# Attention pass of a four-layer graph kernel: stages of a pair spread over more ticks, with deeper rings

### Which function is being tuned?

```
k_j = k[src] + e ;  v_j = v[src] + e ;  e = edge_attr @ We
logits = sum(q[dst] * k_j, axis=-1) / sqrt(16)          # per head
m = segment_max(logits, dst)
ex = exp(logits - m[dst])
agg = segment_sum(ex / segment_sum(ex, dst)[dst] * v_j, dst)
```

### What does the change do?

In the attention pass alone the lists of stages are reordered and the later stages of a pair come later. On DVE the maxima of pair i-1 stay in tick i, the differences move from pair i-1 to pair i-2, and the messages from pair i-1 to pair i-3; the sums on PE and their evacuation on ACT move along. PE transposes the logits of a pair at the end of its own tick. The row ring has 12 places, the equality matrices 10, the logits 3; the additional places lie in space that other passes use. The GAT passes keep their lists and ring sizes.

```diff
@@ -56,6 +56,9 @@
 NPR = NG // 2
 PB = 2 * GC
 RB = 8
+ROWS = {"attn": 12, "gat1": 8, "gat2": 8}
+FIRST_ROWS = 9
+SAMES = {"attn": 10, "gat1": 8, "gat2": 8}
 AHEAD = 2
 BEHIND = 7
 PIECES = NT // HI
...
@@ -301,12 +304,16 @@
                                                        **dict(zip(letters, dims)))
         wide_w = H2 * (D + 1)
-        row_b = place(0, P, RB, GC, 2 * D)
+        row_b = place(0, P, FIRST_ROWS, GC, 2 * D)
+        row_c = place(18020, P, ROWS["attn"] - FIRST_ROWS, GC, 2 * D)
         q_b = place(9700, P, UNROLL, GC, D)
         er_c = place(9700, P, CH, H2)
         same_f = place(11748, P, RB, GC, P)
         msg = place(15844, P, 4, GC * wide_w)
+        msg_a = place(15844, P, 4, GC * H1 * (C1 + 1))
+        same_c = [place(at, P, GC, P) for at in (21092, 23124)]
         o_b = place(22036, P, 2, GC * wide_w)
+        o_a = place(22036, P, 2, GC * H1 * (C1 + 1))
...
-        logit = sb("logit", [P, 2, PB * H1])
+        logit = sb("logit", [P, 3, PB * H1])
         dif = sb("dif", [P, 2, PB * H1])
...
+        LOGITS = {"attn": 3, "gat1": 2, "gat2": 2}
+
+        def rows_at(p, g):
+
+            s = g % ROWS[p]
+            return row_b[:, s, :, :] if s < FIRST_ROWS else row_c[:, s - FIRST_ROWS, :, :]
+
+        def same_at(p, g):
+
+            s = g % SAMES[p]
+            return same_f[:, s, :, :] if s < RB else same_c[s - RB]
+
+        def messages_of(p):
+
+            return msg_a if p == "attn" else msg
+
...
                         pool.wait_ge(rows_in.of(n), rows_in.at(p, n, 1))
-                        pool.wait_ge(msg_done.sem, msg_done.at(p, n, RB))
+                    if n >= ROWS[p]:
+                        pool.wait_ge(msg_done.sem, msg_done.at(p, n, ROWS[p]))
                     for k in range(GC):
                         at = n * GC + k
-                        g.indirect_dma_start(out=row_b[:, n % RB, k, 0:row_tab[p].shape[1]], out_offset=None,
+                        g.indirect_dma_start(out=rows_at(p, n)[:, k, 0:row_tab[p].shape[1]], out_offset=None,
                                              in_=row_tab[p],
                                              in_offset=bass.IndirectOffsetOnAxis(ap=src_i[:, at:at + 1], axis=0))\
                          .then_inc(rows_in.of(n), 16)
...
                 def same_f32(g):
                     act.wait_ge(same_in.of(g), same_in.at(p, g))
-                    if g >= RB:
-                        act.wait_ge(sum_done.sem, sum_done.at(p, g, RB))
-                    copy(same_f[:, g % RB, :, :], same_b[:, g % UNROLL, :, :]).then_inc(same_f_done.sem, 1)
+                    if g >= SAMES[p]:
+                        act.wait_ge(sum_done.sem, sum_done.at(p, g, SAMES[p]))
+                    copy(same_at(p, g), same_b[:, g % UNROLL, :, :]).then_inc(same_f_done.sem, 1)
...
                 if p == "attn":
-                    ticks([(evac, 2, -4), (keep_max, 1, -1), (attr_sb, 2, 2), (exps, 1, -1), (evac, 2, -3),
-                           (attr_sb, 2, 3), (same_f32, 2, 3), (same_f32, 2, 4), (store_ends, 2, -4), (store_ends, 2, -3)])
+                    ticks([(evac, 2, -7), (attr_sb, 2, 2), (same_f32, 2, 3), (evac, 2, -6), (attr_sb, 2, 3), (same_f32, 2, 4),
+                           (exps, 1, -2), (keep_max, 1, -1), (store_ends, 2, -7), (store_ends, 2, -6)])
                 else:
                     ticks([(evac, 2, -4), (keep_max, 1, -1), (exps, 1, -1), (evac, 2, -3),
                            (same_f32, 2, 3), (same_f32, 2, 4), (store_ends, 2, -4), (store_ends, 2, -3)])
...
                     pe.wait_ge(logit_done.sem, logit_done.at(p, 2 * i + 1))
                     if i >= 1:
                         pe.wait_ge(fwd_done.sem, fwd_done.at(p, i, 1))
-                    nc.tensor.transpose(bank(TURN_BANK[p])[0:kh, 0:P], logit[:, i % 2, 0:kh], ident[:, :])\
+                    nc.tensor.transpose(bank(TURN_BANK[p])[0:kh, 0:P], logit[:, i % LOGITS[p], 0:kh], ident[:, :])\
                         .then_inc(logit_t_done.sem, 1)
...
-                        i = mm(o, same_f[:, g % RB, k, :], msg[:, g % 4, k * W:(k + 1) * W], start=True, stop=True)
+                        i = mm(o, same_at(p, g)[:, k, :], messages_of(p)[:, g % 4, k * W:(k + 1) * W], start=True, stop=True)
                         if p == "gat1" and k == 1:
                             i.then_inc(half_sum.sem, 1)
                     i.then_inc(sum_done.sem, 1)
                 if p == "attn":
-                    ticks([(logit_t, 1, -1), (sums, 2, -4), (attr_t, 2, 2), (edge_terms, 2, 1), (dst_rows, 2, 1),
-                           (max_t, 1, -1), (sums, 2, -3), (attr_t, 2, 3), (edge_terms, 2, 2), (dst_rows, 2, 2)])
+                    ticks([(attr_t, 2, 2), (edge_terms, 2, 1), (dst_rows, 2, 1), (sums, 2, -6),
+                           (attr_t, 2, 3), (edge_terms, 2, 2), (dst_rows, 2, 2), (sums, 2, -5), (logit_t, 1, 0), (max_t, 1, -1)])
                 else:
                     ticks([(logit_t, 1, -1), (sums, 2, -4), (max_t, 1, -1), (sums, 2, -3)])
...
-                        dve.wait_ge(dif_done.sem, dif_done.at(p, i, 2))
-                    l = logit[:, i % 2, g % 2 * GC * heads:(g % 2 + 1) * GC * heads]
+                    if i >= LOGITS[p]:
+                        dve.wait_ge(logit_t_done.sem, logit_t_done.at(p, i, LOGITS[p]))
+                        dve.wait_ge(dif_done.sem, dif_done.at(p, i, LOGITS[p]))
+                    l = logit[:, i % LOGITS[p], g % 2 * GC * heads:(g % 2 + 1) * GC * heads]
                     if p == "attn":
                         v.reduce_sum(l, prod[:, :, :].rearrange("p k (h c) -> p (k h) c", h=heads), axis=AX_X)\
                             .then_inc(logit_done.sem, 1)
...
-                ticks([(maxima, 1, -1), (terms, 2, 0), (difs, 1, -1), (terms, 2, 1), (messages, 2, -2), (messages, 2, -1)])
+                if p == "attn":
+                    ticks([(terms, 2, 0), (messages, 2, -6), (terms, 2, 1), (messages, 2, -5), (difs, 1, -2), (maxima, 1, -1)])
+                else:
+                    ticks([(maxima, 1, -1), (terms, 2, 0), (difs, 1, -1), (terms, 2, 1), (messages, 2, -2), (messages, 2, -1)])
                 k0 = span_end(p) - SPAN_STEPS
```

More of the change, by code:

```diff
@@ L138, in ticks @@
 def ticks(stages):
-    for i in range(-2, NPR + 2):
+    for i in range(-2, NPR + 4):
         for what, per, off in stages:
@@ L1188, in store_ends @@
                     act.wait_ge(evac_done.sem, evac_done.at(p, g))
-                    act.dma_start(v_out[g], o_b[:, g % 2, 0:GC * W].rearrange("p (k c) -> p k c", k=GC))\
+                    act.dma_start(v_out[g], (o_a if p == "attn" else o_b)[:, g % 2, 0:GC * W].rearrange("p (k c) -> p k c", k=GC))\
                        .then_inc(ends_out.of(g), 16)
@@ L1206, in exps @@
                     s0 = i % 2 * 2
-                    o = msg[:, s0:s0 + 2, 0:GC * W].rearrange("p s (k c) -> p s k c", k=GC)[:, :, :, heads * nc_:W]
+                    o = messages_of(p)[:, s0:s0 + 2, 0:GC * W].rearrange("p s (k c) -> p s k c", k=GC)[:, :, :, heads * nc_:W]
                     if p != "attn":
@@ L1217, in same_f32 @@
                     act.wait_ge(same_in.of(g), same_in.at(p, g))
-                    if g >= RB:
-                        act.wait_ge(sum_done.sem, sum_done.at(p, g, RB))
-                    copy(same_f[:, g % RB, :, :], same_b[:, g % UNROLL, :, :]).then_inc(same_f_done.sem, 1)
+                    if g >= SAMES[p]:
+                        act.wait_ge(sum_done.sem, sum_done.at(p, g, SAMES[p]))
+                    copy(same_at(p, g), same_b[:, g % UNROLL, :, :]).then_inc(same_f_done.sem, 1)
                 def evac(g):
-                    o = o_b[:, g % 2, 0:GC * W].rearrange("p (k c) -> p k c", k=GC)
+                    o = (o_a if p == "attn" else o_b)[:, g % 2, 0:GC * W].rearrange("p (k c) -> p k c", k=GC)
                     if g >= 2:
@@ L1612, in dst_rows @@
                     for k in range(GC):
-                        i = mm(bank((3, 7)[g % 2])[:, k * D:(k + 1) * D], same_f[:, g % RB, k, :],
+                        i = mm(bank((3, 7)[g % 2])[:, k * D:(k + 1) * D], same_at(p, g)[:, k, :],
                                q_b[:, g % UNROLL, k, :], start=True, stop=True)
@@ L2260, in terms @@
                         dve.wait_ge(e_done.sem, e_done.at(p, g))
-                        kv = row_b[:, r, :, :].rearrange("p k (s c) -> p k s c", s=2)
+                        kv = rows_at(p, g).rearrange("p k (s c) -> p k s c", s=2)
                         tt(kv, kv, bc(bank((1, 6)[g % 2]).rearrange("p (k s c) -> p k s c", k=GC, s=1), [P, GC, 2, D]),
@@ L2264, in terms @@
                         dve.wait_ge(kve_done.sem, kve_done.at(p, g))
-                        tt(prod[:, :, :], row_b[:, r, :, 0:D], bank((3, 7)[g % 2]).rearrange("p (k c) -> p k c", k=GC),
+                        tt(prod[:, :, :], rows_at(p, g)[:, :, 0:D], bank((3, 7)[g % 2]).rearrange("p (k c) -> p k c", k=GC),
                            ALU.mult).then_inc(prod_done.sem, 1)
@@ L2269, in terms @@
```

(18 more changed lines are left out.)

### What does the profiler show before the change?

One profiled execution on the slowest core, in us unless ns is written; L12 is line 12 of the kernel. 1 busy time (PEld: TensorE's weight loads), 2 busy tenths in 40 slices (PEclk: granted clock), 3 DMA queues, 4 the chain that ended last, 5 costly groups with the idle time before them and its releaser, 6 DMA issues.

```text
span 2926.7 us, 33478 instructions
## 1 busy us (share of the span) xinstructions
PE 2165.8 (74%) x10859; PEld 1498.4 (51%) x10859; DVE 1423.8 (49%) x3094; ACT 963.7 (33%) x2148; POOL 1365.5 (47%) x1417
## 2 busy tenths in 40 slices
PE   5999999748988887555777776683444444499998
PEld 4666666527777776342333333352333333266666
DVE  8766555447777676644445444332222222621423
ACT  4422222233333333564444444242222222301202
POOL 3000000177777775367777775347777775300000
PEclk9777778878898898677888888695555555599999
DMA  9588854048999996116877877315566664465361
GB/s 207 161 284 274 299 193 163 19 137 248 259 266 263 265 261 196 39 33 186 249 234 234 254 234 220 92 28 131 130 131 135 132 133 108 137 205 184 117 202 39
DMA packets 518583, 517.97 MB, mean 177 GB/s; under 512 B 153344, under 2 KB 463763, under 8 KB 517227
## 3 DMA queue, kind: packets, MB, share of 16 engines
q1 hardware_dynamic: 310349, 267.63, 30.6%
q0 software_dynamic: 50528, 115.22, 16.4%
q10 hardware_dynamic: 157534, 132.98, 14.9%
HBM read 301.53 MB, written 227.32 MB: 181 GB/s over the span
## 4 chain that ended last, share of the span: by engine, by line
POOL 35%; PE 35%; issue 14%; DVE 9%; DMA 4%; ACT 2%; POOLq 0%; SPq 0%; ACTq 0%; DVEq 0%
POOL arena L1041 33%; PE ps L1570 10%; PE ps L1464 7%; PE ps L1474 7%; PE ps L1552 2%; PE ps L1646 2%; DMA arena<-t_gat,src_i 1%; DVE arena L1972 1%; PE ps L1832 1%; PE ps L1680 1%; DVE arena L2322 1%; DVE arena L2431 1%; ACT arena L1072 1%; PE ps L1822 1%; POOL starts_q L992 1%
## 5 line engine op out<-in xcount | busy, mean ns | idle before, releaser
L1072 ACT ACTIVATE arena<-ps 128x774 f32<-128x774 f32 (+8 forms) x689 | 492.8, 730 | 1257.6 <-PE ps L1646 627.8
L1041 POOL DMA_INDIRECT arena<-t_gat,src_i x784 | 741.4, 946 | 239.0 <-issue 233.2
L1646 PE MATMUL ps<-arena 128*128 128x136 f32 (+2 forms) x2352 | 683.8, 451 | 84.8 <-DVE arena L2322 72.2
L1646 PEld LDWEIGHTS ps<-arena 128*128 128x128 f32 x2352 | 458.7, 259 | 234.2 <-DVE arena L2322 106.3
L1041 POOL DMA_INDIRECT arena<-t_attn,src_i x392 | 382.8, 976 | 126.7 <-issue 114.3
L1621 PE MATMUL ps<-ident,logit 128*64 128x128 f32 (+2 forms) x147 | 48.2, 328 | 395.0 <-DVE logit L2283 325.9
L1570 PE MATMUL ps<-arena 128*128 128x384 bf16 x1850 | 308.2, 331 | 32.9 <-DVE rec L2478 30.5
L2270 DVE TENSOR_TENSOR z_b<-arena 128x12 f32<-128x12 f32 (+1 forms) x196 | 33.5, 171 | 577.0 <-DMA arena<-t_gat,src_i 569.8
L1570 PEld LDWEIGHTS ps<-arena 128*128 128x128 bf16 x1850 | 182.8, 99 | 158.1 <-issue 41.7
L1000 POOL TENSOR_TENSOR arena<-arena,r_L_gnn_gamma 128x512 f32<-128x512 f32 (+1 forms) x7 | 8.1, 1153 | 516.0 <-ACT arena L1282 515.9
L1621 PEld LDWEIGHTS ps<-ident,logit 128*64 128x64 f32 (+2 forms) x147 | 14.3, 97 | 436.5 <-DVE logit L2283 359.2
(11 more groups left out here) (321 smaller groups left out, 2744.0 us busy)
## 6 DMA issues: line engine op xcount, KB each, us to landing
ends_gat<-arena ACTq DMA_DIRECT2D x98, 774.0 KB
arena<-adj_hbm SPq DMA_DIRECT2D x90, 640.0 KB, 4.0
same_b<-same_hbm SPq DMA_DIRECT2D x294, 128.0 KB
adj_hbm<-arena SPq DMA_DIRECT2D x9, 3200.0 KB, 12.6
ends_attn<-arena ACTq DMA_DIRECT2D x98, 272.0 KB
ends_gat<-arena ACTq DMA_DIRECT2D x98, 258.0 KB
arena<-edst SPq DMA_DIRECT2D x98, 256.0 KB, 4.4
starts_q<-zrow SPq DMA_DIRECT2D x28, 896.0 KB, 6.9
```

Source lines behind the costliest of these rows:

```text
L1041: g.indirect_dma_start(out=row_b[:, n % RB, k, 0:row_tab[p].shape[1]], out_offset=None, in_=row_tab[p], in_offset=bass.IndirectOffsetOnAxi ...
L1072: return a.activation(o, i, ACT.Copy)
L1646: i = mm(o, same_f[:, g % RB, k, :], msg[:, g % 4, k * W:(k + 1) * W], start=True, stop=True)
```

### How long did it take before?

| | us |
|---|---|
| median of 3 runs | 2927.28 |
| lowest, highest | 2925.42, 2928.92 |
| profiled execution, its own time | 2928.3 |
| profiled execution, its span | 2926.7 |
| PE, DVE, ACT, POOL busy over the span | 2165.8, 1423.8, 963.7, 1365.5 |

### Faster or slower?

New time over old: 1.0039, so close to no change.

| | before | changed |
|---|---|---|
| median, us | 2928.4 (10 runs) | 2940.86 (9 runs) |
| lowest, highest | 2925.42, 2935.66 | 2937.22, 2943.83 |
| profiled execution, own time / span | 2928.3 / 2926.7 | 2934.06 / 2932.4 |

Slower by 0.39%: ratio 1.0039, interval [1.0029, 1.0049]. The time was predicted as 2930 us and as no change that counts; at 0.39% the second holds, and the time lies 2.9 us above the top of the stated range.

What follows compares the result with a forecast made beforehand. The prediction took GpSimd's issuing of the row gathers to bound the attention pass. It summed 2927.3 us, less 3 in full flow, plus 6 at the end, to 2930 us, range 2919 to 2938.

Steps and rivals of the forecast that it cites:

- the issuing of the gathers: GpSimd in the attention pass: each of 392 row gathers occupies it 976 ns, with about 300 ns more between two.
- the places in the longer rings: Rings of the attention pass: they only restore the slack that the later messages use up; no time of their own given.
- the end of the pass: Behind the last gather: six groups left to sum instead of four, 7.5 us, about 4 at the higher clock; entered as 6.
- the full flow: Stretch where gathers issue every 1.27 us: a gain of 0 to 5 us, entered in the sum as 3 us off.
- two more sums: Behind the last gather: two further groups to sum at 3.0 us each.
- the messages ahead of them: VectorE at the end of the pass: messages before the two added sums, some 1.5 us.
- the 4.4 us of waits for TensorE: GpSimd from 700 to 1150 us: its only waiting beyond the pause between issues, counted as possible gain.
- the first 60 us: Start of the gathers: 42 GpSimd instructions took 60 us against 53 at the later pace; a little gain expected.
- the hold of the gathers by the destination rows: TensorE, standing on the maxima at a tick's end, delays destination rows and so gathers; slower was given 0.26.
- the longer rings only restore the slack: Rings of the attention pass: added places make up for what the later messages use; no size given.
- The way to a faster time that the prediction named strongest: Gathers shorten when VectorE's successive messages are set apart: 0.03 us times 392, 12 us, giving 2919 us; faster 0.17.

### Why was the prediction wrong?

The prediction was no change that counts, 2930 us, in a range of 2919 to 2938 us; measured were 2940.86 us, 12.5 us over before. What it had right: the issuing of the gathers bounds the flow, the places in the longer rings are neutral (with the rings alone the kernel took 2928.55 us against 2928.0), and an added cost lies behind the last gather. Two terms of its sum failed: the end of the pass, put at 6 us, was 10.6 us longer in the trace; and the full flow, from which it took off 3 us, gave nothing back in the timed runs but lost some 5 us (12.5 in all, 7.3 with the late end alone, each known to some 3 us).

**The main cause: more work behind the last gather.** With the messages two ticks and the sums one tick later, more groups are still to be summed when nothing is left to gather. From the last landing to the end of the last sums it is 25.1 us in place of 14.6. With the old order up to pair 42 and the new one only for the last six pairs, the kernel took 7.3 us more than before (interval 4.7 to 10.0), with its end 10.6 us longer in the trace. The prediction counted two more sums, 6.0 us at the rate of before; that part was exact. It set the messages ahead of them at 1.5 us, which makes 7.5, and took 6 us because the sums might run at the higher clock, where it estimated 4; they ran at a granted clock of 0.50, as before. It missed 4.6 us in front of the six sums: a seventh group, 3.0 us, held because its messages stand behind the last `terms`, and a copy that starts 1.6 us late because it waits for a store issued just before. Both follow from the order of the lists, and could have been read there. With four places for the copies, the end behind the landing was 1.5 to 1.8 us shorter, the size of that wait.

**The second cause: gathers held in full flow.** The prediction gave the flow a gain of 0 to 5 us. From waits there was nothing to gain: the 4.4 us of waits for TensorE that it read between 700 and 1150 us are 14 waits of 0.3 us, which is the usual pause between two gathers, and what the gathers were held in the first 60 us beyond that pause was 7.1 us before and 7.1 and 7.3 us in the changed kernel. It named the hold of the gathers by the destination rows only as a way to a slower time, with TensorE standing on the maxima; TensorE stood on the messages instead. How much this hold costs changes from execution to execution. One profile of the changed kernel shows a flow 3.0 us shorter than before and 0.3 us of holds, which is by luck the gain predicted: it comes from the gathers themselves (968 ns in the mean against 976, times 392) and not from waits, and this was the fastest of its executions; another shows it 4.6 us longer with 5.6 us of holds. With the gathers held by group n-3 instead of n-2 from group 12 on, no hold was left and the kernel lost 6.1 us to before, instead of 12.5 and 14.3 in two comparisons.

The step that failed here is "the longer rings only restore the slack". They restore that of the row buffers. The wait that paces the gathers is another one, the destination rows two groups back, and its depth stayed at 2. The waits of TensorE did not go away with the new order; they changed place. From 642 to 1150 us, before:

```profile
PE ps L1621 <- DVE logit L2279: 56.9, 23, 3.8
...
PE ps L1646 <- DVE arena L2322: 5.7, 22, 0.3
```

and changed:

```profile
PE ps L1670 <- DVE arena L2346: 49.0, 43, 2.8
```

(total us, times, longest). The 56.9 us on the logits became 49.0 us on the messages. These are three pairs old, but VectorE's list puts them behind the `terms` of the newest group, so they too wait for rows that have just landed. In the hold that was followed in the trace, TensorE stood 3.15 us on such messages and then took 2.08 us for the destination rows in place of 1.16, and the gather waited 1.89 us for them. Taking stages apart in number of pairs does not take them apart in time while one engine's list puts an old stage behind a new one.

**The way to a faster time that the prediction named strongest**, that setting the messages apart shortens the gathers themselves by up to 12 us, is not borne out at that size: the mean of a gather was 976 ns before and 968 and 973 ns in two profiles of the changed kernel, 392 times 0.008 or 0.003 us, 3 us or 1. In the changed kernel with less holding it was 979 ns, so even that is not sure.

What stays open: putting the old order back for the last five pairs gave only 5.2 us, because the tick of the switch itself held the gathers for 7.3 us; a switch without that cost was not tried. The two parts found, 7.3 us by the end alone and 6.4 or 8.2 us by the holds, add to 13.7 or 15.5 where 12.5 and 14.3 were measured. Their intervals are some 3 us wide each way, and the kernel with the old order put back late speaks for less in the flow (9.1 us over before, of which 7.3 are the switch), so the split is no finer than that. And the kernel with less holding is only 6.1 us slower though from the landing its end is 10.9 us longer in its profile (25.5 against 14.6) and its flow no shorter (509.1 us against 508.2). Its profiled execution was 2939.46 us, over its median; whether the flow is some 3 us shorter in the others, as in one profile of the changed kernel, no run shows. Why the lower clock level held gathers in the changed kernel only, although the kernel before has as many groups of destination rows at that level (eight between 700 and 1140 us), is not shown either.

### What carries over to other kernels?

A tick by which the last stages are moved back is paid at the end of the pass, where no producer hides it: here one tick of the sums brought two groups more at 3.0 us each, and the order inside the lists a third group and a wait for a store. So count the groups left there and what each waits for, the store behind the copy included. A wait that a profile puts down to an engine is only a cost by what it exceeds the usual pause. Before lengthening a ring, find the wait that paces the producer; a longer ring elsewhere does nothing for it. And a stage that is old in number is only old in time if it stands ahead of the new one in its engine's list.

### What did the runs show of the hardware?

In one place followed in the changed kernel, TensorE stood 3.15 us before the sums at 841.6 us, and its next matmuls ran at the lower of its two levels: eight in 2.18 us instead of 1.19, with a granted clock of 0.50 from 841.0 to 849.4 us against 0.95 before. At the end of the pass, where it does 2.15 us of work in each 3.0 us, the granted clock was 0.50 from 1160 to 1210 us, and all eight-matmul sums took 2.15 us there; the kernel before shows the same at its end (0.50 from 1160 to 1200 us). So work that slips from full flow behind the last gather is dearer there for two reasons: it is hidden no longer, and it runs at half the clock. The last rows took 3.75 to 6.14 us from the issue of the gather to the start of the work on them in the profiles read, so an end of the pass is better measured from the landing than from the last issue.
